# An attention stage's joint: softmax in halves with its exponentials in PSUM, value products made before the value stage opens, first block reordered

**Profile.** How to read it: one execution, slowest core, us unless ns; L and a number is a source line. 1 busy time by engine, 2 the same in 40 slices (tenths; PEclk the granted TensorE clock), 3 DMA queues, 4 the chain that set the end, 5 groups by cost and what they waited for, 6 DMA issues and landing times. The chain is left out here.

```text
span 1054.0 us, 36890 instructions
## 1 busy us (share of the span) xinstructions
PE 804.5 (76%) x16113; PEld 593.1 (56%) x16113; DVE 678.4 (64%) x1459; ACT 403.8 (38%) x915; POOL 320.8 (30%) x198
## 2 busy tenths in 40 slices
PE   0499296899999955999932899566778777777797
PEld 0366142322222215888822899566777776776786
DVE  4898388778888785466648999745555555553122
ACT  0298252122222344466543566433333333331121
POOL 0023373789999900111100000232222222210000
PEclk9999598799999976899965999878998899898899
DMA  9566643376555430255330676489999999998687
GB/s 365 118 194 159 132 82 105 116 271 190 174 182 176 140 81 5 66 181 122 84 79 0 171 190 179 99 189 252 278 285 286 283 289 284 282 281 178 190 243 210
DMA packets 284673, 189.44 MB, mean 180 GB/s; under 512 B 29396, under 2 KB 275893, under 8 KB 283381
## 3 DMA queue, kind: packets, MB, share of 16 engines
q1 hardware_dynamic: 207411, 139.95, 49.3%
q10 hardware_dynamic: 75138, 44.14, 16.6%
q0 software_dynamic: 2048, 4.36, 2.0%
HBM read 154.50 MB, written 33.07 MB: 178 GB/s over the span
## 5 line engine op out<-in xcount | busy, mean ns | idle before, releaser
L2036 PE MATMUL po<-pa,room 128*32 128x16 f32 x8320 | 147.7, 219 | 66.4 <-DMA room<-_L_conv_weight_imag_dram 36.6
L2036 PEld LDWEIGHTS po<-pa,room 128*32 128x32 f32 x8320 | 144.9, 163 | 74.5 <-issue 63.3
L981 POOL TENSOR_TENSOR q<-lead 128x1536 f32<-128x1536 f32 (+1 forms) x51 | 170.3, 3367 | 29.4 <-POOLq L650 13.8
L1080 DVE TENSOR_TENSOR q<-pw,lead 128x1536 f32<-128x1536 f32 (+1 forms) x85 | 140.9, 1704 | 16.9 <-PE acc L1026 11.9
L1989 POOL COPY cols<-y 128x512 f32<-128x512 f32 x32 | 36.7, 1147 | 324.8 <-PE px L2023 184.8
L1026 PE MATMUL acc<-q,pt 128*32 128x384 f32 (+1 forms) x1088 | 104.2, 495 | 13.1 <-DVE q L1080 13.1
L2177 DVE TENSOR_TENSOR osl<-po,neg 128x128 f32<-128x128 f32 x64 | 18.4, 288 | 133.1 <-ACT neg L2110 133.1
L2110 ACT ACTIVATE neg<-po 128x272 f32<-128x272 f32 x32 | 12.7, 398 | 179.8 <-issue 166.6
L2023 PE MATMUL px<-wbat,cols 128*32 128x130 f32 x2176 | 78.0, 297 | 3.0 <-DVE wbat L2148 3.0
L1026 PEld LDWEIGHTS acc<-q,pt 128*32 128x32 f32 x1088 | 28.1, 110 | 87.5 <-issue 58.3
L2023 PEld LDWEIGHTS px<-wbat,cols 128*32 128x32 f32 x2176 | 68.4, 121 | 3.7 <-DVE wbat L2148 3.1
(11 more groups left out here) (334 smaller groups left out, 1540.3 us busy)
## 6 DMA issues: line engine op xcount, KB each, us to landing
room<-_L_conv_weight_real_dram ACTq DMA_DIRECT2D x32, 520.0 KB, 8.4
room<-_L_conv_weight_imag_dram ACTq DMA_DIRECT2D x32, 520.0 KB, 11.2
room<-_L_conv_weight_real_dram SPq DMA_DIRECT2D x32, 520.0 KB, 6.3
room<-_L_conv_weight_imag_dram SPq DMA_DIRECT2D x32, 520.0 KB, 9.6
lead<-xns SPq DMA_DIRECT2D x64, 192.0 KB, 3.0
lead<-wv SPq DMA_DIRECT2D x16, 576.0 KB, 5.9
yall<-in_x_dram SPq DMA_DIRECT2D x4, 2048.0 KB, 14.6
xd<-in_x_dram SPq DMA_DIRECT2D x16, 512.0 KB, 4.2
```

The costliest lines, as they stand in the source:

```text
L981: nc.gpsimd.tensor_tensor(q2[:, t % 2, :, :, 0:m], bc(weights(blk, n), 2, NB), spectra(blk), ALU.mult).then_inc(s_qp, 1)
L1080: V.tensor_tensor(q1[:, t % 2, :, :, 0:m], bc(pw[t % 4][:, 0:3 * m].rearrange("p (r m) -> p r m", r=3), 2, NB), spectra(blk), ALU.mult).th ...
L2036: e = nc.tensor.matmul(po[u][32 * g:32 * g + 32, 512 * q + 16 * m:512 * q + 16 * m + 16], wsl[u][:, :, q * KWF + KWF - 1 - kw], xsl[u][:, ...
```

**Timings so far.**

| | before |
|---|---|
| time, median of 3 runs | 1052.03 us (1050.84 to 1057.9) |
| profiled execution | 1055.65 us, span 1054.0 us |
| score stage, first product to last | 124.90 to 171.5 us |
| value stage, first GpSimd product | 185.04 us |
| VectorE, score products (L885) | 26, mean 1619 ns |
| GpSimd, score products (L763) | 26, mean 1270 ns |
| GpSimd, value products (L981) | 51, 170.3 us busy, mean 3367 ns |
| VectorE, value products (L1080) | 85, 140.9 us busy, mean 1704 ns |

**Computes.**

```python
xn = _inorm(xa, norm1_w, norm1_b)
k = _fno_layer(xn, Kcw, Ksw, Hs, Ws)
q = _fno_layer(xn, Qcw, Qsw, Hs, Ws)
v = _fno_layer(xn, Vcw, Vsw, H, W)
...
scores = jnp.einsum('bntk,bnsk->bnts', qf, kf) / (np.float32(np.sqrt(Hs * Ws)) * temperature)
p_attn = jax.nn.softmax(scores, axis=-1)
av = jnp.einsum('bnts,bnsk->bntk', p_attn, vf)
...
p = _fno_layer(av, Pcw, Psw, H, W)
a = _inorm(p + xa, attn_w, attn_b)
```

**Change tried.** The exponentials are written to the PSUM banks of the scores, and the softmax goes in two halves of 16 heads through VectorE, ScalarE and TensorE. In score steps 0 and 1 VectorE makes all 16 heads' products and GpSimd none. The selection for the skip sums moves from VectorE, ahead of the stage, to GpSimd behind its score products; the skip sums themselves move into the transposes of the probabilities and the first value block. GpSimd's first two value products and VectorE's first one (from weights spread in advance) are made before the value stage opens. Block 0 takes its chunks in the order 0, 2, 4, 1, 3, 7, 5, 6. Two Gram chunks go ahead of the first score step, the Gram sum is made in four 32 x 32 parts, and two of ScalarE's three copies of factors follow later.

```diff
...
+        q2 = att.enter_context(nc.sbuf_tensor("q2", [128, 2, 3, NB, MB], F32))
+        q0 = room[:, 2 * M2 + 1024:2 * M2 + 1024 + 3 * NB * MB].rearrange("p (r b m) -> p r b m", r=3, b=NB)
+        pw = [att.enter_context(nc.psum_tensor(f"pw{i}", [128, 512], F32)) for i in range(4)]
+        pm = [att.enter_context(nc.psum_tensor(f"pm{i}", [128, 512], F32)) for i in range(2)]
+        skip = pm[0][:, NI:2 * NI]
...
+        def skip_mixing(pe, half):
+
+            for b in range(NB):
+                i = slice(32 * b, 32 * b + 32)
+                for k in range(NCK // 2 * half, NCK // 2 * (half + 1)):
+                    m = nc.tensor.matmul(skip[i, i], vsel[:, k, :], pt[:, k, i], start=(k == 0), stop=(k == NCK - 1))
+            m.then_inc(s_am, 1)
...
-            ex = sb("ex", [128, NHD, NT])
             mx = sb("mx", [128, NHD])
-            prob = sb("prob", [128, NCK, NT, PB])
+            prob = room[:, 2 * M2:2 * M2 + 1024].rearrange("p (k s j) -> p k s j", k=NCK, s=NT)
...
+            ex = psc[:, :].rearrange("p (n s) -> p n s", s=NT)
...
+            NDV, ALONE = 11, 2
...
-            BESIDE = [2 if j < KW - NZ + 2 else 1 if j < NZ - 2 else 0 for j in range(NZ)]
+            FRONT = 2
+            BESIDE = [2 if j < KW - FRONT - NZ + 2 else 1 if j < NZ - 2 else 0 for j in range(NZ)]
...
+                for j in range(ALONE, NZ):
...
+                sel = Chain(pool, s_vs)
+                P = nc.gpsimd
+                pool.wait_ge(s_vp, 48)
+                sel.link(P.tensor_tensor(vpc[:, 0, :], vpc[:, 0, :], vpc[:, 1, :], ALU.mult))
+                heads = vpc[:, 0, :].rearrange("p (k j) -> p k j", j=PB)
+                sel.link(P.tensor_tensor(heads, heads, bc(dsel[:, NT:NT + PB], 1, NCK), ALU.mult))
+                sel.link(P.tensor_tensor(heads[:, :, 0:2], heads[:, :, 0:2], heads[:, :, 2:4], ALU.add))
+                sel.link(P.tensor_tensor(vp[:, :], heads[:, :, 0], heads[:, :, 1], ALU.add))
+                sel.link(P.tensor_tensor(vsel[:, :, :], bc(dsel[:, 0:NT], 1, NCK), bc(vp[:, :], 2, NT), ALU.mult))
+                pool.wait_ge(s_blk[0], 16 * (NB + 1))
+                for t in range(2):
+                    nc.gpsimd.tensor_tensor(q2[:, t], bc(weights(0, t), 2, NB), spectra(0), ALU.mult).then_inc(s_qp, 1)
...
-                act.activation(xr[:, 1, 0:RW], xr[:, 0, 0:RW], ACT.Copy)
-                act.activation(xr[:, 1, RW:2 * RW], xr[:, 0, 2 * RW:3 * RW], ACT.Copy, scale=-1.0)
-                act.activation(xr[:, 1, 2 * RW:3 * RW], xr[:, 0, RW:2 * RW], ACT.Copy, scale=-1.0).then_inc(s_fac2, 1)
+                act.activation(xr[:, 1, 0:RW], xr[:, 0, 0:RW], ACT.Copy).then_inc(s_fac2, 1)
+
+                def other_factors():
+                    act.wait_ge(s_fac, 2)
+                    act.activation(xr[:, 1, RW:2 * RW], xr[:, 0, 2 * RW:3 * RW], ACT.Copy, scale=-1.0)
+                    act.activation(xr[:, 1, 2 * RW:3 * RW], xr[:, 0, RW:2 * RW], ACT.Copy, scale=-1.0).then_inc(s_fac2, 1)
...
+                for kw in range(FRONT):
+                    gram_copies(kw)
...
-                act.wait_ge(s_mx, 1)
-                act.activation(ex[:, :, :], sco[:, :, :], ACT.Exp).then_inc(s_ex, 1)
-                act.wait_ge(s_ex, 1)
-                act.wait_ge(s_pt, 1)
-                act.activation(pt[:, 0:NCK // 2, :], psc[:, 0:512].rearrange("p (k i) -> p k i", i=NI), ACT.Copy)
+                for half in range(2):
+                    n = slice(NHD // 2 * half, NHD // 2 * (half + 1))
+                    act.wait_ge(s_mx, half + 1)
+                    act.activation(ex[:, n], sco[:, n], ACT.Exp).then_inc(s_ex, 1)
+                act.wait_ge(s_ex, 2)
+                for half in range(2):
+                    act.wait_ge(s_pt, half + 1)
+                    act.activation(pt[:, NCK // 2 * half:NCK // 2 * (half + 1), :], psc[:, 512 * half:512 * half + 512].rearrange("p (k i) -> p k i", i=NI), ACT.Copy).then_inc(s_pc, 1)
...
-                    nc.tensor.matmul(pgr[:, 0:NI], xg[:, kw % 2, 0, :], xg[:, kw % 2, 1, :],
-                                     start=(kw == 0), stop=(kw == KW - 1)).then_inc(s_gr, 1)
+                    for b in range(NB):
+                        i = slice(32 * b, 32 * b + 32)
+                        m = nc.tensor.matmul(pgr[i, 0:NT], xg[:, kw % 2, 0, i], xg[:, kw % 2, 1, i], start=(kw == 0), stop=(kw == KW - 1))
+                    m.then_inc(s_gr, 1)
...
+                pe.wait_ge(s_xn, 1)
+                pe.wait_ge(s_xh, 1)
+                for kw in range(FRONT):
+                    gram_transpose(kw)
...
+                    if j == 0:
+                        for kw in range(FRONT):
+                            gram_step(kw)
...
-                pe.wait_ge(s_p, 1)
+                pe.wait_ge(s_sel, 32)
+                pe.wait_ge(s_wvs, 16 * (1 + 4 * NPL))
+                pe.wait_ge(s_z, NZ)
+                pe.wait_ge(s_rc, 2 * NCH)
+                pe.wait_ge(s_tc, KW)
+                pe.wait_ge(s_tw, KW)
+                for t in range(4):
+                    spread(pe, t)
                 for k in range(NCK):
+                    if k == NCK // 2:
+                        pe.wait_ge(s_vs, 5)
+                        pe.wait_ge(s_pc, 1)
+                        skip_mixing(pe, 0)
+                    if k % (NCK // 2) == 0:
+                        pe.wait_ge(s_p, k // (NCK // 2) + 1)
...
-                dve.wait_ge(s_vp, 48)
-                ch.link(V.tensor_tensor(vpc[:, 0, :], vpc[:, 0, :], vpc[:, 1, :], ALU.mult))
-                heads = vpc[:, 0, :].rearrange("p (k j) -> p k j", j=PB)
-                ch.link(V.tensor_tensor(heads, heads, bc(dsel[:, NT:NT + PB], 1, NCK), ALU.mult))
-                ch.link(V.reduce_sum(vp[:, :], heads, axis=AX.X))
-                V.tensor_tensor(vsel[:, :, :], bc(dsel[:, 0:NT], 1, NCK), bc(vp[:, :], 2, NT), ALU.mult)
...
+                V.memset(skip, 0.0)
...
-                V.tensor_tensor(so, re, im, ALU.add)
+                V.tensor_tensor(so, re, im, ALU.add).then_inc(s_fac, 1)
...
+                    nd = NDV if j >= ALONE else 16
+                    w = gt[:, k, 16 * half:16 * half + nd]
...
                 dve.wait_ge(s_gr, KW)
-                for b in range(NB):
-                    s = V.tensor_copy(gram[32 * b:32 * b + 32, :], pgr[32 * b:32 * b + 32, 32 * b:32 * b + 32])
-                ch.link(s)
-
-                ch.link(V.tensor_tensor(sco[:, :, :], bc(qkb[:, :], 2, NT), bc(gram[:, :], 1, NHD), ALU.mult))
-                dve.wait_ge(s_zu, NZ)
-                ch.link(V.tensor_tensor(sco[:, :, :], sco[:, :, :], psc[:, :].rearrange("p (n s) -> p n s", n=NHD), ALU.add))
-                ch.link(V.reduce_max(mx[:, :], sco[:, :, :], axis=AX.X))
-                V.tensor_tensor(sco[:, :, :], sco[:, :, :], bc(mx[:, :], 2, NT), ALU.subtract).then_inc(s_mx, 1)
-                dve.wait_ge(s_ex, 1)
-                ch.link(V.reduce_sum(mx[:, :], ex[:, :, :], axis=AX.X))
-                ch.link(V.reciprocal(mx[:, :], mx[:, :]))
+                ch.link(V.tensor_tensor(sco[:, :, :], bc(qkb[:, :], 2, NT), bc(pgr[:, 0:NT], 1, NHD), ALU.mult))
+                for half in range(2):
+                    n = slice(NHD // 2 * half, NHD // 2 * (half + 1))
+                    dve.wait_ge(s_zu, NZ - 1 + half)
+                    ch.link(V.tensor_tensor(sco[:, n], sco[:, n], psc[:, 512 * half:512 * half + 512].rearrange("p (n s) -> p n s", s=NT), ALU.add))
+                    ch.link(V.reduce_max(mx[:, n], sco[:, n], axis=AX.X))
+                    V.tensor_tensor(sco[:, n], sco[:, n], bc(mx[:, n], 2, NT), ALU.subtract).then_inc(s_mx, 1)
                 exk, mxk = ex[:, :, :].rearrange("p (k j) s -> p k j s", j=PB), mx[:, :].rearrange("p (k j) -> p k j", j=PB)
-                V.tensor_tensor(by_head, exk, bc(mxk, 3, NT), ALU.mult).then_inc(s_p, 1)
-                dve.wait_ge(s_pt, 2)
-                V.tensor_copy(pt[:, NCK // 2:NCK, :], psc[:, 512:1024].rearrange("p (k i) -> p k i", i=NI))
+                for half in range(2):
+                    n, q = (slice(w // 2 * half, w // 2 * (half + 1)) for w in (NHD, NCK))
+                    dve.wait_ge(s_mx, half + 1)
+                    dve.wait_ge(s_ex, half + 1)
+                    ch.link(V.reduce_sum(mx[:, n], ex[:, n], axis=AX.X))
+                    ch.link(V.reciprocal(mx[:, n], mx[:, n]))
+                    V.tensor_tensor(by_head[:, q], exk[:, q], bc(mxk[:, q], 3, NT), ALU.mult).then_inc(s_p, 1)
+                dve.wait_ge(s_w3, 1)
+                dve.wait_ge(s_blk[0], 16 * (NB + 1))
+                V.tensor_tensor(q0, bc(pw[0][:, 0:3 * MB].rearrange("p (r m) -> p r m", r=3), 2, NB), spectra(0), ALU.mult).then_inc(s_q, 1)
...
+            MIX_AT, MIX_FIRST = (3, 6), (5, 6)
+            FIRST_ORDER = (0, 2, 4, 1, 3, 7, 5, 6)
...
+                        sp.wait_ge(s_qu, 1)
...
+                        if t < 2:
+                            continue
...
+                act.wait_ge(s_am, 2)
```

(137 more changed lines are left out.)

**After the run.** The edit saved 1.2% of the run time.

| | before | after |
|---|---|---|
| time, median of 4 runs | 1051.43 us (1049.73 to 1057.9) | 1039.89 us (1038.12 to 1041.34) |
| ratio after to before | | 0.9877, 95% interval 0.9852 to 0.9902 |
| profiled execution | 1055.65 us, span 1054.0 us | 1038.12 us, span 1036.1 us |
| score products, first start to last end | 124.90 to 171.55 us | 120.19 to 164.53 us |
| value stage, first TensorE product | 190.58 us | 179.65 us |

By the medians the change is worth 11.5 us, by the ratio 12.9 (10.3 to 15.6 by its interval). In the two profiled executions the value stage ends 14.2 us earlier. The two spans differ by 17.9 us; the 3.7 us beyond the 14.2 come from stages that the change doesn't touch, and the profiled execution before was 4.2 us over its median, so they aren't counted here.

The account below looks back on a forecast made before the run. VectorE was taken to pace the score stage and GpSimd the value stage. GpSimd's third value product 16 us earlier, less about 3 us given back, made 13 us off: 1039 us, 8 in 10 between 1033 and 1046.

Parts of the forecast that it names:

- the join: End of score products to value stage: about 11 us remain, stage starts near 179.5, GpSimd's third product near 181.5, 16 us earlier.
- What bounds: VectorE paces the score stage with 26 products of about 1.6 us; GpSimd paces the value stage, busy 48.55 of 50 us.
- The start: Before the score stage: without VectorE's skip-sum chain and with one factor copied first, first score product at 120.1, 4.8 us earlier.
- The loop: Score loop: two steps made by VectorE alone cost 1.5 us, two Gram chunks fewer give about 1 us.
- Given back: Value stage: block 2's load waits for VectorE's fifth product, two large loads behind it collide with block 3; about 3 us lost.
- The way to a slower kernel: Before the value stage: GpSimd's early products and skip-sum chain and VectorE's softmax slow each other, opening past 190: 1058 us.

**Why the prediction was right.**

It forecast 1039 us (1033 to 1046); 1039.89 us were measured. The change made the kernel faster because the score products begin 4.7 us earlier and lose less time in the loop, so that they end 7.0 us earlier (164.53 instead of 171.55 us), and because the value stage opens with products in hand, so that GpSimd, its bottleneck, starts its third value product 15.1 us earlier (182.60 instead of 197.70). The value stage ends 14.2 us earlier; by the medians of the whole kernel 11.5 us are left, by the ratio 12.9, with an interval of 10.3 to 15.6. The mechanism was the forecast one in outline, but the time at which the value stage opens came out right by luck: the forecast had the wrong engines last there (see the join).

- **What bounds.** The prediction took GpSimd's products as the pace of the value stage. That holds: busy 48.75 of 50 us from 250 to 300 us, against 48.55 before.
- **The start.** The first score product was to come 4.8 us earlier, since VectorE no longer waits for the chain of the skip-sum selection and ScalarE copies one factor instead of three before the first transposes. It came 4.71 us earlier. With the selection back ahead of VectorE's scaling and all three copies back ahead of the first transposes (and the clearing of the skip sums out of the way), the first score product was at 125.52 us instead of 120.19, the value stage ended 3.6 us later, and the kernel took 1043.72 us.
- **The loop, half a microsecond lost.** Mis-sized. The two wide steps were to cost 1.5 us and two Gram chunks fewer to give 1. From the first score product to the end of the last, the loop became 2.3 us shorter: VectorE's products took 0.7 us more, and its waits for TensorE fell from 4.4 to 2.2 us. With GpSimd's share put back into the first two steps and the two Gram chunks back into the loop, idle time was 5.7 us instead of 2.8 and the value stage ended 3.1 us later.
- **The join, 11 us from the last score product.** Wrong step. The score products were to end near 167.2 us and the softmax to be through 11 us later, near 178.2; GpSimd's two early products, whose load was to land near 172, were to end last, near 179, and so to set the opening near 179.5. It came at 179.65, but the other way round. The load went out 7.2 us earlier (160.11 instead of 167.27), not 4, and GpSimd was done at 175.64. Last was the path over VectorE, TensorE and ScalarE, whose final copy of probabilities ended at 179.34: the join took 15.1 us (164.53 to 179.65), more than the 13.5 before. The prediction let GpSimd's early products run beside VectorE's softmax at no cost. VectorE's second subtraction, with both inputs in SBUF, stood until GpSimd's first product was done, 3.14 us instead of 0.69. With the two products held back until after it, it took 0.69 us and the stage opened at 176.92. TensorE's skip sums between the two halves' transposes (1.33 us) were left out as well. These 4 us and the score loop's earlier end (4.3 us forecast, 7.0 measured) happened to bring the longer path to the time forecast for GpSimd's.
- **The value of products in hand.** The prediction counted only where GpSimd's third product begins. With the two early products made in the value stage again, that product began just 1.15 us later, yet the stage ended 6.6 us later (1045.97 us): TensorE waited 1.97 and 1.87 us for GpSimd at the opening, its granted clock stayed at 0.50 until about 192.5 us instead of 182.5, and VectorE, its buffers full, stood 7.42 us. Conversely, with the subtraction freed, the third product came 2.7 us earlier and the stage's end only 0.3 us; in that execution TensorE's clock fell for a while behind the opening. So the start of the third product doesn't set the end alone. How much of either is waiting and how much is TensorE's clock, which the prediction left out, stays open; in the kernel before, whose stage opened at 185.04 us, the clock was 0.50 from 185 to 190 us too.
- **Given back, 3 us.** Mis-sized. The load of block 2 and a collision of loads at block 3 were to cost 3 us. GpSimd's waits behind its third product grew from 9.7 to 10.5 us, 0.8 us. Block 2's load held neither GpSimd nor VectorE; the wait for block 3's was 2.4 us, 3.4 before; what grew were two waits for TensorE, 1.89 and 1.38 us.
- **The way to a slower kernel** (softmax and early products slow each other, opening past 190 us). The collision came, but cost 2.45 us.

Of the parts, undone one by one, the start (3.6 us), the loop's opening (3.1) and the early products (6.6) come to 13.3 of the 14.2 us at the end of the value stage, each in one execution. By the ratios of the times they come to 4.4, 2.6 and 2.6 of 12.9 us, and each of these intervals overlaps the changed kernel's; that of the start undone together with the collision it brought (1050.67 us, ratio 0.9971) does not. What the softmax in halves adds is open: with it in one piece the stage opened 3.8 us later, but the ratios differ by 1.6 us only, and a table load of 1.28 us had moved onto the path.

**What to carry to other kernels.**

Where GpSimd sets the pace of a stage, give it and TensorE work in hand before the stage opens; judge it by the waits of all engines in the first blocks and by TensorE's granted clock there, not by the bottleneck's start alone. An opening that comes when it was forecast proves little until the engine that ended last is the one forecast. Before moving GpSimd work beside another stage, look there for VectorE operations that read two SBUF operands, and see which of the two begins first. A faster join may be lost again in the waits of the blocks behind it, as 2.4 of 2.7 us were in one execution here.

**What the runs showed of the hardware.**

A VectorE operation with two SBUF inputs and a GpSimd product that reads SBUF did not run side by side: the one that began second waited until the other was done. The 128 x 512 subtraction took 3.14 us beside a GpSimd product, 0.69 with the product held back; the 128 x 544 addition took 5.07 us when it began 0.14 us after GpSimd's sum and 0.72 when it began 0.05 us before it. It holds for GpSimd too: its product took 3.96 us when it began 0.04 us after the subtraction, and 3.42 when it began first. A clearing of 0.17 us decided which, and with it 4 us of the first score product. Operations that read one operand from PSUM went on beside GpSimd, such as the softmax's division (1.07 us a half; 1.05 with GpSimd idle).

The Trainium skill, page "SBUF — State Buffer", section "Who interferes with whom", states that a VectorE instruction with two SBUF inputs contends with a GpSimd instruction that reads SBUF, and that the order of issue decides which blocks. The traces agree: 3.14 us against 0.69, and 5.07 against 0.72.
